# An attention kernel's opening: row maxima from plain q and k for the first unit, from fp32 products of the split parts for the second

### Which function is being tuned?

```python
result = embeddings @ w_qkv                      # (8, 512, 128) @ (128, 384)
result = result.reshape(b, s, 3, NUM_HEADS, HEAD)
q, k, v = ...                                    # 16 heads of 8 columns
scores = jnp.einsum('bnqd,bnkd->bnqk', q, k) / jnp.sqrt(jnp.float32(h))
probs = jax.nn.softmax(scores, axis=-1)
ctx = jnp.einsum('bnqk,bnkd->bnqd', probs, v)
x = _layernorm(x + ctx)
x = _layernorm(x + ffn(x))                       # 16 experts, 8 chosen, and a shared one
```

### Which lines change?

w_unit now holds one copy of each head's 8 columns, the other 24 of its 32 columns being zero. The first unit's q is copied by ScalarE and its k by VectorE from PSUM into unit_rows, in plain fp32, and the 16 score blocks of that unit are fp32 products of these. The split rows of the first unit now come through DRAM like the others (load_slot(0), behind load_slot(1)). The second unit's 16 score blocks use the same split rows as before, read as fp32. The projections of k and v stand between the first unit's scores instead of ahead of them; the subtraction that gives the low part of the first shift stands behind the second unit's second maximum; w_unit is loaded from ScalarE's queue; the banks of the first unit start at bank 0, its two projections go to banks 2 and 3.

```diff
             load_xT(0)
-            sp.dma_start(w_unit_sb[:].rearrange("p i d -> p (i d)"), w_unit).then_inc(w_unit_loaded, DMA)
             sp.dma_start(w_sb[:], w_qkv).then_inc(w_loaded, DMA)
...
             load_slot(1)
+            load_slot(0)
             load_slot(2)
+            sp.wait_ge(slot_loaded[0], slot_loads(1))
             spread_shift(0, 0)
...
+            def first_unit_q(src):
+                act.wait_ge(unit_projected, 1)
+                act.copy(unit_rows[:, 0, :], src[:]).then_inc(unit_q_copied, 1)
...
-            first_unit_high(0, ps_bank[0])
-            first_unit_high(1, ps_bank[1])
+            act.dma_start(w_unit_sb[:].rearrange("p i d -> p (i d)"), w_unit).then_inc(w_unit_loaded, DMA)
+            first_unit_q(ps_bank[2])
...
+            def first_maximum(i):
+                dve.wait_ge(scores_q, i + 1)
+                h, t = q_head_tile(i)
+                dve.tensor_reduce(maxima[:, 0, TILES * h + t:TILES * h + t + 1], ps_bank[i % BANKS][:],
+                                  AX_X, ALU.max).then_inc(scores_q_used, 1)
...
-            def first_unit_rows(i, src, rows):
-
-                low = 1 + i
-                dve.wait_ge(unit_highs, i + 1)
-                dve.tensor_scalar(unit_part[:, i, :], unit_high[:, i, :].bitcast(F32), high_sign[:, low:low + 1],
-                                  pad_value[:, i:i + 1], ALU.mult, ALU.add).then_inc(unit_parts, 1)
-                dve.wait_ge(unit_parts, i + 1)
-                dve.scalar_tensor_tensor(rows[:, 0, :], src[:], row_kind[:, low:low + 1], unit_part[:, i, :],
-                                         ALU.mult, ALU.add).then_inc(unit_rows, 1)
+            def first_unit_k(src):
+                dve.wait_ge(unit_projected, 2)
+                dve.tensor_copy(unit_rows[:, 1, :], src[:]).then_inc(unit_k_copied, 1)
...
-            take_row_kinds()
-            first_unit_rows(0, ps_bank[0], q_aug)
-            first_unit_rows(1, ps_bank[1], k_aug)
-            first_qk_low(0, ps_k[1])
-            for u in range(AHEAD):
-                for i in range(UNIT):
-                    take_maximum(u, 0, UNIT * u + i, u, False)
-                    if u == 0 and i == 1:
-                        first_qk_low(1, ps_k[2])
-                if u == 0:
+            first_unit_k(ps_bank[3])
+            for i in range(UNIT):
+                first_maximum(i)
+                if i == 0:
+                    first_qk_low(0, ps_k[1])
+                if i == 3:
+                    first_qk_low(1, ps_k[2])
+            for i in range(UNIT, UNIT * AHEAD):
+                take_maximum(1, 0, i, 1, False)
+                if i == UNIT + 1:
                     first_shift_low()
...
+            def first_score_q(i):
+
+                h, t = q_head_tile(i)
+                rows = slice(h * ROWS, (h + 1) * ROWS)
+                if i >= BANKS:
+                    pe.wait_ge(scores_q_used, i - BANKS + 1)
+                pe.matmul(ps_bank[i % BANKS][:], unit_rows[rows, 0, t * P:(t + 1) * P],
+                          unit_rows[rows, 1, :], start=True, stop=True).then_inc(scores_q, 1)
+
+            def second_score_q(i):
+
+                h, t = q_head_tile(i)
+                rows = slice(h * ROWS, (h + 1) * ROWS)
+                pe.matmul(bank("q", (i - UNIT * AHEAD) % SCORES)[:],
+                          q_aug[rows, 1, t * P:(t + 1) * P].bitcast(F32), k_aug[rows, 1, :].bitcast(F32),
+                          start=True, stop=True).then_inc(scores_q, 1)
...
             pe.wait_ge(w_loaded, DMA)
             project_qk(0, ps_k[1]).then_inc(qk_projected, 1)
-            project_qk(1, ps_k[2]).then_inc(qk_projected, 1)
-            project_v(ps_k[0])
-            for u in range(AHEAD):
-                if u == 0:
-                    pe.wait_ge(unit_rows, 2)
-                else:
-                    pe.wait_ge(slot_loaded[u], slot_loads(u, 1))
-                for i in range(UNIT * u, UNIT * (u + 1)):
-                    wait_bank(("q", i + UNIT * AHEAD), -1, ahead=True)
-                    score_q(i)
-                    if i == UNIT + 2:
-                        wait_bank(("max", GROUPS - 1), -1, ahead=True)
-                        pe.wait_ge(ident_set, 1)
-                        turn_maxima(0, 0, bank("max", GROUPS - 1))
+            pe.wait_ge(unit_q_copied, 1)
+            pe.wait_ge(unit_k_copied, 1)
+            for i in range(UNIT):
+                first_score_q(i)
+                if i == 3:
+                    project_qk(1, ps_k[2]).then_inc(qk_projected, 1)
+                if i == 7:
+                    project_v(ps_k[0])
+            pe.wait_ge(slot_loaded[1], slot_loads(1))
+            for i in range(UNIT, UNIT * AHEAD):
+                wait_bank(("q", i + UNIT * AHEAD), -1, ahead=True)
+                second_score_q(i)
+                if i == UNIT + 2:
+                    wait_bank(("max", GROUPS - 1), -1, ahead=True)
+                    pe.wait_ge(ident_set, 1)
+                    turn_maxima(0, 0, bank("max", GROUPS - 1))
...
-        rows = np.zeros((P, 2, GROUP, ROWS // HEAD, HEAD), w.dtype)
-        rows[:, :, :, :SHIFT_ROW // HEAD] = w.reshape(P, 3, HEADS, 1, HEAD)[:, :2, :GROUP]
+        rows = np.zeros((P, 2, GROUP, ROWS), w.dtype)
+        rows[:, :, :, :HEAD] = w.reshape(P, 3, HEADS, HEAD)[:, :2, :GROUP]
```

More of the change, by code:

```diff
@@ L146, in q_head_tile, with slot_loads @@
     return (i + 2) % GROUP, i // GROUP % TILES
-def slot_loads(g, units):
-    return DMA * 2 * (units - (g == 0))
+def slot_loads(units):
+    return DMA * 2 * units
 def build(nc, x, xT, w_qkv, w_unit, w_nets, w_downs, gate_wT, expert_bias, out):
@@ L474, in attention @@
         w_unit_sb = sb("w_unit_sb", [P, 2, P])
[L475 to L479, removed]
+        unit_rows = sb("unit_rows", [P, 2, SEQ])
         qk_raw = sb("qk_raw", [P, 2, SEQ])
@@ L505, in attention @@
         w_unit_loaded = sem("w_unit_loaded")
-        row_kinds = sem("row_kinds")
-        row_signs = sem("row_signs")
         unit_projected = sem("unit_projected")
-        unit_highs = sem("unit_highs")
-        unit_parts = sem("unit_parts")
-        unit_rows = sem("unit_rows")
+        unit_q_copied = sem("unit_q_copied")
+        unit_k_copied = sem("unit_k_copied")
         stream_loaded = sem("stream_loaded")
@@ L621, in body @@
                     if g == 0 and not last:
-                        sp.wait_ge(slot_loaded[3], slot_loads(3, b + 1))
+                        sp.wait_ge(slot_loaded[3], slot_loads(b + 1))
                         write_rows(b + 1)
             load_xT(0)
-            sp.dma_start(w_unit_sb[:].rearrange("p i d -> p (i d)"), w_unit).then_inc(w_unit_loaded, DMA)
             sp.dma_start(w_sb[:], w_qkv).then_inc(w_loaded, DMA)
@@ L775, in stage_qk @@
                 act.copy(qk_raw[:, i, :], src[:]).then_inc(qk_staged, 1)
-            def first_unit_high(i, src):
-                act.wait_ge(unit_projected, i + 1)
-                act.copy(unit_high[:, i, :], src[:]).then_inc(unit_highs, 1)
+            def first_unit_q(src):
+                act.wait_ge(unit_projected, 1)
+                act.copy(unit_rows[:, 0, :], src[:]).then_inc(unit_q_copied, 1)
             def first_qk(i, src):
@@ L1002, in body @@
                             pe.wait_ge(shift_loaded, GROUP * DMA * (u + 1))
+                            if first and g == 0:
+                                pe.wait_ge(slot_loaded[0], slot_loads(1))
                         if last and i == TAIL + len(ps_k):
@@ L1013, in body @@
                             if i == UNIT * g:
-                                pe.wait_ge(slot_loaded[g_next], slot_loads(g_next, b + 1 + (g + AHEAD) // GROUPS))
+                                pe.wait_ge(slot_loaded[g_next], slot_loads(b + 1 + (g + AHEAD) // GROUPS))
                             wait_bank(("q", i), b, first, last)
@@ L1064, in _ @@
             for i in range(2):
-                pe.matmul(ps_bank[i][:], w_unit_sb[:, i, :], xT_sb[:], start=True, stop=True
+                pe.matmul(ps_bank[2 + i][:], w_unit_sb[:, i, :], xT_sb[:], start=True, stop=True
                           ).then_inc(unit_projected, 1)
```

### What does the profiler show before the change?

The page is one execution under the profiler, slowest core; times in us unless marked ns, Lnnn a source line. Parts: engine busy times, 40 slices in busy tenths (PEclk is TensorE's granted clock), DMA queues, the critical chain, the costliest instruction groups (busy, mean ns, idle before and its releaser), DMA issues. The chain is left out here.

```text
span 706.4 us, 13763 instructions
## 1 busy us (share of the span) xinstructions
PE 679.1 (96%) x3568; PEld 375.3 (53%) x3568; DVE 578.0 (82%) x1109; ACT 452.6 (64%) x859; POOL 360.6 (51%) x405
## 2 busy tenths in 40 slices
PE   7899999999999999999997999999999999999995
PEld 4433343433434434343333677777777777777773
DVE  6969997999999979999952677878878797978655
ACT  2268887988989878898887544545454545435431
POOL 3033533425335252352343776666686767676673
PEclk8569998999999989999999999999999999999998
DMA  5344341422424223242304114060604224050600
GB/s 160 106 151 139 96 152 55 149 72 77 138 78 129 69 94 120 84 130 63 111 5 186 55 43 199 1 255 0 253 1 165 90 77 178 17 238 0 254 1 30
DMA packets 34137, 74.51 MB, mean 105 GB/s; under 512 B 4129, under 2 KB 13601, under 8 KB 29889
## 3 DMA queue, kind: packets, MB, share of 16 engines
q1 hardware_dynamic: 33296, 71.99, 29.0%
q0 software_dynamic: 816, 2.23, 1.1%
HBM read 58.21 MB, written 15.99 MB: 105 GB/s over the span
## 5 line engine op out<-in xcount | busy, mean ns | idle before, releaser
L800 ACT ACTIVATE probs<-ps_k 128x512 f32<-128x512 f32 x500 | 264.7, 605 | 48.9 <-PE ps_k L935 45.2
L847 DVE TENSOR_REDUCE maxima<-ps_bank 128x1 f32<-128x512 f32 x384 | 245.2, 682 | 25.8 <-PE ps_bank L928 19.2
L1190 POOL TENSOR_TENSOR hidden<-gated,weights 128x512 f32<-128x512 f32 x128 | 188.9, 1492 | 96.5 <-DVE gated L1294 84.5
L1230 ACT ACTIVATE silu<-ps_gate 128x512 f32<-128x512 f32 x136 | 80.7, 598 | 133.8 <-PE ps_gate L1339 133.6
L935 PE MATMUL ps_k<-q_aug,k_aug 32*128 32x512 f32 x500 | 153.2, 496 | 5.7 <-ACT probs L800 5.2
L928 PE MATMUL ps_bank<-k_aug,q_aug 32*128 32x512 f32 x384 | 148.1, 518 | 4.1 <-DVE maxima L847 3.6
L948 PE MATMUL ps_sum<-probs,v_ones 128*32 128x512 f32 x1024 | 143.0, 632 | 0.9 <-ACT probs L800 0.9
L935 PEld LDWEIGHTS ps_k<-q_aug,k_aug 32*128 32x128 f32 x500 | 64.7, 189 | 130.5 <-ACT probs L800 111.1
L1294 DVE TENSOR_TENSOR gated<-silu,ps_up 128x512 f32<-128x512 f32 x128 | 85.7, 683 | 43.6 <-PE ps_up L1339 22.9
L659 POOL TENSOR_TENSOR shift<-shift_raw,ones 16x128 fp32r<-16x128 f32 x31 | 13.8, 445 | 149.4 <-ACT shift_raw L765 149.3
L847 DVE TENSOR_REDUCE maxima<-ps_turned 128x1 f32<-128x512 f32 x128 | 86.9, 679 | 3.7 <-PE ps_bank L928 2.0
(11 more groups left out here) (137 smaller groups left out, 846.2 us busy)
## 6 DMA issues: line engine op xcount, KB each, us to landing
weights<-combine_rows SPq DMA_DIRECT2D x32, 1024.0 KB, 7.8
k_aug<-k_rows SPq DMA_DIRECT2D x31, 256.0 KB, 2.7
q_aug<-q_rows SPq DMA_DIRECT2D x31, 256.0 KB, 2.9
q_rows<-qk_high SPq DMA_DIRECT2D x16, 256.0 KB, 3.0
k_rows<-qk_high SPq DMA_DIRECT2D x16, 256.0 KB, 3.4
net_raw<-w_nets POOLq DMA_DIRECT2D x17, 128.0 KB, 2.4
xT_sb<-xT SPq DMA_DIRECT2D x8, 256.0 KB, 2.9
q_rows<-qk_low SPq DMA_DIRECT2D x8, 256.0 KB, 3.1
```

The costliest lines, as they stand in the source:

```text
L800: act.activation(probs[:, t, h, :], score_slot(i, last)[:], ACT.Exp, scale=ATT_SCALE).then_inc(exp_done, 1)
L847: dve.tensor_reduce(maxima[:, parity, TILES * h + t:TILES * h + t + 1], bank("q", (i - UNIT * AHEAD) % SCORES)[:], AX_X, ALU.max).then_inc ...
L1190: pool.tensor_tensor(hidden[:, s % RING, :], gated[:, s % UP_RING, :], r.weights[:, e, :], ALU.mult).then_inc(hidden_done, 1)
L1230: act.activation(silu[:, s % UP_RING, :], ps_gate[s % 2][:], ACT.Silu).then_inc(silu_done, 1)
```

### How fast was the old version?

| | |
|---|---|
| median of three runs | 705.73 us (703.15 to 715.56) |
| the profiled execution | 708.06 us, its span 706.4 us |
| TensorE matmul busy | 679.1 us, 96% |
| VectorE busy | 578.0 us, 82% |
| ScalarE busy | 452.6 us, 64% |
| GpSimd busy | 360.6 us, 51% |
| TensorE clock granted, mean | 0.959 of full |

### Did it help?

The edit cost 0.8% of the run time.

The changed kernel took 711.42 us in the median of 18 runs, the kernel before 706.32 in 18: ratio 1.008, 95% interval 1.0053 to 1.0107. It is slower by 0.8%, inside the band of 2%. The ratio, and the means further down, leave out executions more than 1.5% above the fastest of their kernel. The execution profiled took 713.67 us, its span 712.0 us.

A forecast was written before the change was run, and what follows sets the result against it. The prediction took VectorE to set the opening's pace, 0.60 us a maximum, unless half clock made two-pass scores slower. From 705.7 us, less 2 for the opening's net gain, plus 3.7 for second passes: 707 us, range 699.5 to 716.

The forecast's parts named there:

- only the opening changes: Whole kernel: only the part before the first exponential changes; the 640 us behind it merely start earlier or later.
- VectorE sets the pace there: Opening, first maximum to end of the 32nd: VectorE sets the pace at 0.60 us a maximum.
- 9.7 us for the first maximum: First unit: without the operations building split rows, the first maximum starts near 9.7, a gain of 1.3 us.
- 1.3 us less of the pause for the shift: Second unit: the shift's low part moves behind two maxima, hiding about 1.3 us of the 1.63 us pause.
- The wait of about 1 us for the second unit's rows: Second unit: k's low part comes some 0.5 us later, rows land later, VectorE waits about 1 us.
- a second pass overlaps the next score's first: Two-pass fp32 scores: if passes overlap so, the pitch is 0.47 us at full clock, 0.94 at half.
- the projections between the scores to hold the clock through the first unit: First unit: projections between the scores hold the clock, which fell before while only scores ran.
- The sum: Whole kernel: 705.7 - 2 + 3.7 = 707 us.
- the clock to be lost for two thirds of the second unit: Second unit: clock lost for about two thirds, costing 11 x 0.34 = 3.7 us.
- The strongest way to slower: Scores: passes of different scores do not overlap at half clock, 1.88 a score; sixteen add 20 us: 724.
- The term for the second pass: Second unit: two-pass scores at half clock take 0.34 us more than VectorE needs, 3.7 us in all.

### Why the prediction held in time, and which of its steps were wrong

The main cause: the second unit's scores became two fp32 passes in a stretch where the granted clock was 0.50. A PSUM bank then took 2.85 us to go round (2.10 from the start of the score at 28.22 to its maximum at 30.32, 0.69 for the maximum, 0.06 to the next score at 31.07), and the blocks went round three banks: 0.95 us a maximum, where VectorE alone needs 0.60. The unit's 16 maxima took 14.2 us instead of 9.6; 0.8 of this is the pause and the subtraction for the shift, which moved into the unit, and the second pass costs the rest, 3.8 us. This part alone, put into the kernel before, lengthened the 9.6 us to 13.3 and gave a ratio of 1.0088 (1.0046 to 1.0129). Straight lines through all executions compare the kernels at the same time spent at 0.50: so taken, the changed kernel is 6.1 us slower than the one before (standard error 0.3), and the kernel before with the second unit in fp32 3.6 us (0.5). With the second unit taken back to one pass in the changed kernel, the pitch was 0.60 again and 2.5 us (0.5) were left. These came down to 0.2 (0.5) when the projections of k and v were put back ahead of the first unit's scores.

Step by step:

- It said that only the opening changes and that VectorE sets the pace there, 0.60 us a maximum. With one-pass scores the pitch was 0.60 in every trace, at either clock level (in the trace before from 11.00 to 11.60 at 1.00, and from 14.59 to 20.57, ten maxima, at 0.50). The pace held. That only the opening counts was not borne out: see what stays open.
- It gave 9.7 us for the first maximum instead of 11.0, and 1.3 us less of the pause for the shift. Measured in two traces: 10.04 and 9.54 (before 11.00 and 11.39), and pauses of 0.63 and 0.64 instead of 1.63 and 1.64, that is 1.0 less. Held in the main, the second gain smaller. The wait of about 1 us for the second unit's rows was 1.00 and 0.99.
- It did not count the banks. In the trace of the kernel before two further scores began beside the first; the fourth started 1.28 us later (11.74 against 10.46), behind the first maximum, in the first score's bank. That only three banks are in use in such a stretch could be seen there, and it is what the next step lacks.
- It said that a second pass overlaps the next score's first, so that TensorE gets through a score in 0.47 us at full clock and 0.94 at half. The 0.47 is a quarter of the 1.88 us of the four records in the earlier trace rows, the 0.94 its double and the 0.34 what that is above 0.60: the author's estimate, and no run shows one pass taking its turn behind the other like this. The number was met (0.95), by coincidence: the reason was wrong. Passes of up to four scores ran side by side (first passes at 16.22 and 16.24); what set the pitch was the round of a bank over the number of banks. With the same products at the same 0.50 the round stayed at 2.85 us, and four banks in place of three made 0.71 a maximum of it. At 1.00 and with four banks the fp32 maxima came 0.60 apart; three banks at 1.00 did not occur.
- It expected the projections between the scores to hold the clock through the first unit. In three of the four traces that have them there and no filler product the clock fell at about 14 or 15, and VectorE stood for 1.93 to 1.98 behind the projection of v, which took 2.06 us in the changed kernel in place of 1.05. In the fourth the clock held until about 20 and the pause was 0.36. The sum had no term for a product that now stands between VectorE and its next block.
- It expected the clock to be lost for two thirds of the second unit, 11 x 0.34 = 3.7 us. The clock was down for the whole unit in both traces, so the share was wrong, and yet the term came out: 14.2 against 10.4 with one pass is 3.8 us. Luck again: the unit's first three blocks were there in time, and the last seven maxima took 5.0 us (33.18 to 38.21), 0.72 each and not 0.95.
- The strongest way to slower, scores that do not overlap at 1.88 us each, did not come about. With a product over all 128 rows between the scores it did: 2.00 us a score, and 728 to 771 us for the kernel.
- The sum was 707 against 705.7, +1.3; measured was 711.42 against 706.32, +5.1, inside the range (699.5 to 716) and inside 2%. That range is wide enough to hold an error of several us. The term for the second pass was right in size. The sum was short by the pause behind the projection of v, up to 2 us by the clock, and by what is lost behind the opening. At the first transposed score the changed kernel was 5.2 us late in one pair of traces and 2.7 in the other.

What stays open. At the copy of v after the 18th exponential, some 50 us into the kernel, the changed kernel is 2.0 and 2.6 us late in two pairs of traces, but its executions are 5.3 us longer in the mean (710.4 and 705.1). With the second unit in one pass the first transposed score is only 0.2 to 0.6 us late (31.00 against 30.40 and 30.80), and 2.5 us are lost; putting the projections ahead moves it by 0.6 us (to 30.41) and brings 2.3 of the 2.5 back. So the 2.3 is measured in whole times, but no trace shows its way. That last kernel also reaches the copy of v 2.8 to 3.7 us earlier than the kernel before and is no faster; its clock rose at about 39.2 there, against 48.2 and 45.6, so this lead may be one of the clock in one execution and not of the opening; no run separates the two. An idea was that a clock that rises earlier falls again soon after; it did not stand: a second trace of the changed kernel had no fall between 55 and 75 us, and a second trace of the kernel before had one. Where the clock falls behind the opening differs from execution to execution (three falls in one trace of the kernel before, six in the other), and one or two traces of a kernel do not settle where the rest goes. Nor was it shown what a second unit at full clock would have given.

### What carries over to other kernels?

- A dependent chain through a ring of buffers cost its round, 2.85 us here, divided by the number of buffers that it really used. Doubling the passes of a product at 0.50 was hidden at neither three banks (0.95 us against VectorE's 0.60) nor four (0.71); at 1.00 with four banks it was (0.60). Count the banks that the allocation gives in that very stretch (how many products start together before the first wait shows it), and read the clock of the stretch (0.50 here) and not the kernel's mean (0.96).
- Work put between the items of a stream that another engine waits for can be paid by that engine: with the projection of v between the scores VectorE stood for 1.98 us where the clock was at 0.50, and for 0.36 where it was at 1.00.
- Time a kernel once against itself where the clock falls at varying places. Here that gave a ratio of 1.0061 with an interval that leaves out 1; differences of that size need the time at the low clock beside them.

### What did the runs show of the hardware?

- A busy TensorE did not mean a full clock. With scores of 32 rows and a filler of 128 x 128 x 256 in turn, matmul busy for 40.00 of 40 us, the granted clock stayed at 0.50; with fp32 scores of 32 rows and little else (a transpose of the maxima, the first transposed scores) it did in 14.00 of 14 busy us and in 16.00 of 16. In one execution with the filler, the total at 0.50 was only 23 us, so this did not happen every time.
- Four fp32 products of 32 rows ran wholly side by side, both passes (starts at 16.22 and 16.24, then at 17.23 and 17.25); with a product over all 128 rows between them they did not: a score then took 2.00 us from start to the filler's start at 0.50, and the pair 3.15.
- The first fall of the clock came at about 14 us in one trace of the changed kernel (0.64 from 14 to 15, 0.50 from 15 to 16) and at about 20 in the other (1.00 from 19 to 20, 0.52 from 20 to 21). Over 97 executions of six kernels, each us at 0.50 went with 0.35 us of time.
